# A three-part decoder layer on one core: the order of the whole program laid out instruction by instruction, with other cross-attention products

**Profiler page.** The page is one execution under the profiler, slowest core; times in us unless marked ns, Lnnn a source line. Parts: engine busy times, 40 slices in busy tenths (PEclk is TensorE's granted clock), DMA queues, the critical chain, the costliest instruction groups (busy, mean ns, idle before and its releaser), DMA issues.

```text
span 206.7 us, 5997 instructions
## 1 busy us (share of the span) xinstructions
PE 198.4 (96%) x2417; PEld 188.4 (91%) x2417; DVE 161.3 (78%) x407; ACT 134.7 (65%) x268; POOL 86.5 (42%) x174
## 2 busy tenths in 40 slices
PE   7799998999999999999999999999999999999992
PEld 5598788999999899999998999999989999999992
DVE  1879599679679797998794993744899999997764
ACT  3557847757857858579578564246897977556440
POOL 3495864091081081363010010104789466663420
PEclk9999999999999999999999999999999999999999
DMA  5977594111211212211211100000000011020112
GB/s 182 382 250 199 161 343 111 32 42 35 44 32 35 46 37 46 59 21 35 54 32 36 45 3 0 3 0 0 3 2 0 0 54 51 14 92 0 55 51 101
DMA packets 14204, 13.89 MB, mean 67 GB/s; under 512 B 1888, under 2 KB 12768, under 8 KB 14048
## 3 DMA queue, kind: packets, MB, share of 16 engines
q1 hardware_dynamic: 13888, 13.39, 22.4%
q10 hardware_dynamic: 288, 0.12, 0.3%
HBM read 7.34 MB, written 2.10 MB: 46 GB/s over the span
## 4 chain that ended last, share of the span: by engine, by line
PE 84%; DVE 8%; ACT 3%; DMA 2%; issue 1%; DVEq 1%; SPq 0%; ACTq 0%
PE g_bank L1206 16%; PE g_bank L1192 11%; PE u_bank L1192 8%; PE u_bank L1178 6%; PE u_bank L1240 6%; PE c_bank L1206 4%; PE c_bank L1288 4%; PE o_bank L1255 4%; PE g_bank L1255 4%; PE u_bank L1231 3%; PE u_bank L1206 3%; PE g_bank L1275 2%; DVE probs L815 2%; DVE rowmax L813 2%; PE o_bank L1206 2%; DMA wqkv_raw<-in_w_qkv_dram 2%
## 5 line engine op out<-in xcount | busy, mean ns | idle before, releaser
L300 POOL TENSOR_TENSOR ve<-mv,ln_eps 128x2 f32<-128x2 f32 x16 | 3.1, 195 | 78.5 <-DVE mv L790 78.5
L493 ACT ACTIVATE probs<-probs 128x512 f32<-128x512 f32 x32 | 20.2, 630 | 17.2 <-DVE probs L815 16.7
L815 DVE TENSOR_TENSOR probs<-u_bank,rowmax 128x512 f32<-128x512 f32 x32 | 22.1, 692 | 1.1
L813 DVE TENSOR_REDUCE rowmax<-u_bank 128x8 f32<-128x512 f32 x32 | 21.6, 676 | 0.9 <-PE u_bank L1231 0.9
L501 ACT ACTIVATE probsT<-u_bank 128x512 f32<-128x512 f32 x32 | 18.5, 596 | 4.7 <-PE u_bank L1240 4.7
L1240 PE MATMUL u_bank<-first_sb,probs 128*128 128x128 f32 x128 | 18.7, 275 | 1.2 <-ACT probs L493 1.2
L1240 PEld LDWEIGHTS u_bank<-first_sb,probs 128*128 128x128 f32 x128 | 14.4, 141 | 2.2 <-ACT probs L493 1.8
L787 DVE BATCH_NORM_STATS2 bn<-x_all 128x6 f32<-128x256 f32 x32 | 12.0, 417 | 4.8 <-DMA x_all<-in_x_dram 4.5
L497 ACT ACTIVATE u_bank<-mask_full 128x512 f32<-128x512 f32 x28 | 15.2, 614 | 0.0
L391 POOL TENSOR_TENSOR x_all<-x_all,wqkv_raw 128x512 f32<-128x512 f32 x7 | 9.3, 1336 | 11.5 <-DVE x_all L955 6.7
L1192 PE MATMUL g_bank<-hT_hi,wqkv_hi 128*128 128x256 f32 x64 | 11.5, 301 | 0.4 <-ACT hT_hi L470 0.3
(11 more groups left out here) (284 smaller groups left out, 615.6 us busy)
## 6 DMA issues: line engine op xcount, KB each, us to landing
v_pairs<-v_tok SPq DMA_DIRECT2D x32, 68.0 KB, 2.2
v_all<-in_ctx_dram SPq DMA_DIRECT2D x1, 2048.0 KB, 9.9
k_two<-kT SPq DMA_DIRECT2D x56, 32.0 KB, 2.0
out_dram<-x_all SPq DMA_DIRECT2D x7, 256.0 KB, 2.1
x_all<-in_x_dram SPq DMA_DIRECT2D x1, 1280.0 KB, 10.0
w_raw<-in_weights_dram SPq DMA_DIRECT2D x1, 1032.0 KB, 6.1
x_all<-in_x_dram SPq DMA_DIRECT2D x3, 256.0 KB, 4.7
wqkv_raw<-in_w_qkv_dram SPq DMA_DIRECT2D x3, 256.0 KB, 4.1
```

The lines of the kernel that those rows point to most:

```text
L493: act.activation(p[:, :, :, :], p[:, :, :, :], ACT.Exp, scale=ATT_SCALE).then_inc(exp_sb, 1)
L813: dve.tensor_reduce(rowmax[:, j, :], bank, AX_X, ALU.max).then_inc(max_sb, 1)
L815: dve.tensor_tensor(probs[j][:, :, :, :].rearrange("p u h k -> p (u h) k"), bank, rowmax[:, j, :].unsqueeze(2).broadcast_to([P, TPC * KT * ...
```

**Timings so far.**

| what | value |
|---|---|
| time, median of 3 runs | 208.46 us (208.46 to 208.47) |
| profiled execution: its own time, and its span | 208.48 us, 206.7 us |
| busy PE, PE weight loads, DVE, ACT, POOL | 198.4, 188.4, 161.3, 134.7, 86.5 us |
| PE busy in 0 to 15, 15 to 30 and 30 to 50 us | 15.00, 13.89, 19.27 us |
| PE busy in 50 to 90 and 110 to 200 us | all of it but 0.01 us |
| PE busy in 200 to 207 us | 2.81 us |
| granted TensorE clock, mean over the run | 0.998 |

**Computes.**

```python
x = x + attn(_layernorm(x), W_qkv, b_qkv, W_out, b_out)  # 16 heads, causal, windows of 64
x = x + xattn(_layernorm(x), ctx, ctx, Wh, wg_w, wo_w, gamma, beta)
x = x + ffn(_layernorm(x), W_up, W_down, W_gate, W_expert)

# xattn, heads of 128
Q, K, V = xh @ Wh, kh @ Wh, vh @ Wh                       # kh = vh = context
scores = einsum('bshe,bthe->bhst', Q, K) / sqrt(hd)
masked = scores * Dn                                      # decay mask
A = maximum(abs(masked.sum(axis=0)), 1.0)                 # summed over all 16 sequences
O = einsum('hst,bthe->bshe', A, V)
Y = (O - mu) / sqrt(var + eps) * gamma + beta
return relu(x @ wg_w) * Y @ wo_w

# ffn
shared = relu(x @ W_up.T) @ W_down.T
rw = softmax(top2(x @ W_gate.T)); moe = rw.sum() * (x @ W_expert)
return shared + moe
```

**Change tried.** All engines now get one written-out list of instructions for the whole program instead of `attention(i)`, with many waits left out that other waits imply. In it:

- The Gram matrix is multiplied into the context for all 8 chunks (`cross_keys`), at full precision. `cross_queries` and the split of the Gram matrix are gone; the normalized x is kept at full precision for all chunks (`xF`).
- Gate products take two chunks at once: 512 columns instead of 256. Their split operand is made from `xF` for two chunks, by POOL for pairs 0 to 2, and by ACT and DVE for pair 3.
- The keys of chunk 0 go from PSUM into `k_two` directly, one half by DVE and one by ACT, without the copy in `kT`. DVE normalizes chunk 0 before it splits the first weights, and the scores of chunk 0 stand before the value products of chunk 0 on PE.
- At the end the expert product of chunk 7 and its addition to x come before the last down projection, which is done, added and stored by halves of one sequence.
- The context is loaded in two transfers, and the loads stand in another order.

```diff
-            def cross_queries(c, bank, lo=None):
-                srcT = x1nT_of(c)
-                for gn, xn in ((0, 0), (1, 0), (0, 1)):
...
-                        last = pe.matmul(bank[:, h * TOK:(h + 1) * TOK], gram[gn][:, h, :], srcT[xn][:, h, :],
-                                         start=(gn == xn == h == 0), stop=(xn == 1), skip_group_check=True)
+            def cross_keys(c, bank):
+                for h in range(KT):
+                    last = pe.matmul(bank[:, h * TOK:(h + 1) * TOK], gram_sb[:, h, :], v_all[:, c, h, :],
+                                     start=(h == 0), stop=True, skip_group_check=True)
+                last.then_inc(kp_ps, 1)
...
+            def gate_products(f, bank):
+                for wn, sn in ((0, 0), (1, 0), (0, 1)):
+                    for k in range(KT):
+                        last = pe.matmul(bank[:, :], wg[wn][:, k, f * P:(f + 1) * P], gp[sn][:, k, :],
+                                         start=(wn == sn == k == 0), stop=(sn == 1 and k == KT - 1),
+                                         skip_group_check=True)
+                last.then_inc(w_ps, 1)
...
+            def first_keys(bank):
+                for h in range(2):
+                    last = dve.tensor_scalar(k_two[:, 0, h, :], bank[:, 0:TOK], bqk_sb[:, KT:KT + 1],
+                                             parity[:, h:h + 1], ALU.add, ALU.mult)
+                last.then_inc(keys0_sb, 1)
...
+            pe.wait_ge(hT_hi, 1)
+            pe.wait_ge(wqkv_lo, 1)
+            features(((g_bank[0], 0), (o_bank, 0)), wqkv, D, hT, k_ps, (hT_lo, 1))
+            features(both(g_bank[1]), wqkv, 0, hT, q_ps)
+            pe.wait_ge(keys0_sb, 1)
+            pe.wait_ge(ld_const, 16)
+            gram_product(g_bank[0])
+            pe.wait_ge(hnd_sb, 4)
+            pe.wait_ge(keys1_sb, 1)
+            turn(o_bank, hn, hT_ps)
+            pe.wait_ge(q_sb, 1)
+            scores()
...
+            tokens(both(g_bank[0]), hT, wqkv, D, 2 * D, v_ps)
+            pe.wait_ge(ld_ctx0, 16)
+            cross_keys(0, g_bank[1])
...
+            pool.wait_ge(xf_sb, 2)
+            gp_hi(0)
...
+            hn_out(6)
+            pool.wait_ge(ag2, 6)
+            norm2(2)
+            pool.wait_ge(gpp_hi, 1)
+            gp_lo(pool, 0, gpp_lo)
...
+            pe.wait_ge(gpp_lo, 1)
+            gate_products(0, o_bank)
...
-            pe.wait_ge(uT_hi, 8)
-            tokens(both(c_bank), uT[1], wdn, D, 0, dn_ps, (uT_lo, 8))
+            pe.wait_ge(uT_lo, 8)
+            tokens([(o_bank, 0), (u_bank[3], 0)], uT[1], wdn, D, 0, dn_ps, of=(0,))
+            tokens([(o_bank, 0), (u_bank[3], 0)], uT[1], wdn, D, 0, dn_ps, of=(1,))
...
-            add_down(7, c_bank)
-            dve.wait_ge(dn_sb, 8)
-            add_experts(7, (u_bank[1], g_bank[0]))
+            add_last_down(0, o_bank)
+            dve.wait_ge(dn_ps, 9)
+            add_last_down(1, u_bank[3])
```

More of the change, by code:

```diff
@@ L184, in bass_decoder_layer_kernel @@
[L184 to L191, removed]
@@ new lines, in _ @@
+            spread_keys(4)
+            sp.wait_ge(pv_ps, 8)
+            spread_values(4)
+            sp.wait_ge(k_sb, 5)
+            spread_keys(5)
+            sp.wait_ge(k_sb, 6)
+            spread_keys(6)
+            sp.wait_ge(pv_ps, 10)
+            spread_values(5)
+            sp.wait_ge(pv_ps, 12)
+            spread_values(6)
+            sp.wait_ge(k_sb, 7)
+            spread_keys(7)
+            sp.wait_ge(vt_sb, 8)
+            spread_values(7)
+            sp.wait_ge(out_sb, 1)
@@ L287, in _ @@
+            store(0)
+            sp.wait_ge(out_sb, 2)
+            store(1)
+            sp.wait_ge(out_sb, 3)
+            store(2)
+            sp.wait_ge(out_sb, 4)
+            store(3)
+            sp.wait_ge(out_sb, 5)
+            store(4)
+            sp.wait_ge(out_sb, 6)
+            store(5)
+            sp.wait_ge(dn_sb, 7)
+            store(6)
+            sp.wait_ge(last_sb, 1)
+            store_half(0)
+            sp.wait_ge(last_sb, 2)
+            store_half(1)
             sp.wait_ge(st_out, 16 * (NC - 1 + TPC))
@@ new lines, in _ @@
+            pool.wait_ge(ag1, 2)
+            norm1(0)
+            pool.wait_ge(ld_const, 16)
+            pool.wait_ge(hnd_sb, 2)
+            add_bias(0)
+            pool.wait_ge(ag1, 4)
+            norm1(1)
+            pool.wait_ge(hnd_sb, 4)
+            add_bias(1)
+            pool.wait_ge(ag1, 6)
+            norm1(2)
+            pool.wait_ge(ps1, 3)
+            pool.wait_ge(nm1, 1)
+            pool.wait_ge(hT_ps, 2)
+            hn_out(2)
+            lay_bv()
+            pool.wait_ge(hnp_sb, 2)
@@ new lines, in _ @@
+            add_bias(2)
+            pool.wait_ge(ag1, 8)
+            norm1(3)
+            pool.wait_ge(ld_w, 16)
+            split_later(0)
+            pool.wait_ge(hT_ps, 3)
+            pool.wait_ge(ps1, 4)
+            pool.wait_ge(nm1, 2)
+            hn_out(3)
+            pool.wait_ge(ld_wag, 16)
+            split_wag(0)
+            split_later(1)
+            split_later(2)
+            pool.wait_ge(hnp_sb, 4)
+            add_bias(3)
+            pool.wait_ge(ag1, 10)
+            norm1(4)
@@ new lines, in _ @@
+            split_later(3)
+            pool.wait_ge(hT_ps, 4)
+            pool.wait_ge(ps1, 5)
+            pool.wait_ge(nm1, 3)
+            hn_out(4)
+            pool.wait_ge(ag1, 12)
+            pool.wait_ge(hnp_sb, 6)
+            norm1(5)
+            add_bias(4)
+            split_wag(1)
+            split_later(4)
+            pool.wait_ge(ag2, 2)
+            norm2(0)
+            split_later(5)
+            pool.wait_ge(hT_ps, 5)
+            pool.wait_ge(ps1, 6)
+            pool.wait_ge(nm1, 4)
@@ L394, in _ @@
+            pool.wait_ge(nm1, 6)
+            pool.wait_ge(hT_ps, 7)
+            hn_out(7)
+            pool.wait_ge(ag2, 8)
+            norm2(3)
+            add_bias(6)
+            pool.wait_ge(xf_sb, 4)
+            gp_hi(1)
+            pool.wait_ge(ag2, 10)
+            norm2(4)
+            pool.wait_ge(gpp_hi, 2)
+            gp_lo(pool, 1, gpp_lo)
+            add_bias(7)
+            pool.wait_ge(ag2, 12)
+            norm2(5)
+            pool.wait_ge(ag2, 14)
             norm2(6)
+            pool.wait_ge(ag2, 16)
@@ new lines, in _ @@
+            lay_mask(0)
+            act.wait_ge(k_ps, 2)
+            k_out(1, g_bank[1])
+            act.wait_ge(sub_sb, 3)
+            exps(2)
+            act.wait_ge(sub_sb, 4)
+            exps(3)
+            act.wait_ge(pT_ps, 2)
+            probsT_out(1)
+            act.wait_ge(q_ps, 2)
+            q_out(1, o_bank)
+            act.wait_ge(pT_ps, 3)
+            probsT_out(2)
+            act.wait_ge(pT_ps, 4)
+            probsT_out(3)
+            act.wait_ge(pT_sb, 3)
+            lay_mask(2)
@@ new lines, in _ @@
+            act.wait_ge(pT_ps, 8)
+            probsT_out(3)
+            act.wait_ge(pT_sb, 8)
+            lay_mask(3)
+            lay_mask(2)
+            act.wait_ge(vt_sb, 3)
+            lay_mask(0)
+            act.wait_ge(x1_sb, 1)
+            lay_mask(1)
+            act.wait_ge(kp_ps, 3)
+            copy_out(g_bank[0], kp[2], kp_sb)
+            act.wait_ge(sub_sb, 9)
+            exps(0)
+            act.wait_ge(k_ps, 4)
+            k_out(3, g_bank[1])
+            act.wait_ge(sub_sb, 10)
@@ new lines, in _ @@
+            exps(1)
+            act.wait_ge(pT_ps, 9)
+            probsT_out(0)
+            copy_out(o_bank, attT[0][:, :, :], attT_hi)
+            act.wait_ge(sub_sb, 11)
+            exps(2)
+            act.wait_ge(pT_ps, 10)
+            probsT_out(1)
+            act.wait_ge(pT_sb, 9)
+            lay_mask(0)
+            q_out(3, g_bank[0])
+            act.wait_ge(sub_sb, 12)
+            exps(3)
+            act.wait_ge(v_ps, 4)
+            copy_out(g_bank[1], hT[0][:, :, :], hT_hi)
@@ new lines, in _ @@
+            probsT_out(2)
+            act.wait_ge(pT_sb, 11)
+            lay_mask(2)
+            act.wait_ge(pT_ps, 12)
+            probsT_out(3)
+            act.wait_ge(pT_sb, 12)
+            lay_mask(3)
+            act.wait_ge(x1_sb, 2)
+            lay_mask(1)
+            act.wait_ge(k_ps, 5)
+            act.wait_ge(kh_dma, 384)
+            k_out(4, g_bank[0])
+            act.wait_ge(x1nT_ps, 1)
+            copy_out(g_bank[0], xF[:, :, 0, :], xf_sb)
+            act.wait_ge(sub_sb, 13)
@@ new lines, in _ @@
+            exps(0)
+            act.wait_ge(q_ps, 5)
+            q_out(4, o_bank)
+            act.wait_ge(sub_sb, 14)
+            exps(1)
+            act.wait_ge(pT_ps, 13)
+            probsT_out(0)
+            act.wait_ge(sub_sb, 15)
+            exps(2)
+            act.wait_ge(pT_ps, 14)
+            probsT_out(1)
+            act.wait_ge(sub_sb, 16)
+            exps(3)
+            copy_out(g_bank[1], attT[0][:, :, :], attT_hi)
+            act.wait_ge(pT_ps, 15)
+            probsT_out(2)
@@ new lines, in _ @@
+            exps(0)
+            act.wait_ge(attT_ps, 4)
```

(300 more changed lines are left out.)

1797 lines of the change are left out of this document (932 added, 865 removed).

**Outcome.** New time over old: 1.0984, so slower.

The changed kernel takes 229.03 us (median of 4 runs, 227.96 to 230.11), the kernel before 208.47 us beside it; the ratio is 1.0984, with a 95% interval of 1.0964 to 1.1004. The forecast was 204.3 us. A median takes in all executions of a kernel; a ratio leaves out those that took over 1.5% longer than the fastest of the same kernel.

A forecast was written before the change was run, and what follows sets the result against it. TensorE's work was taken to bound about 37 to 203 us, VectorE's softmax chain the start, additions and the store the end; 208.46 - 0.4 - 0.6 - 1 - 2 - 0.6, plus 0.4 for stalls, gave 204.3 us (201.3 to 208.0).

The forecast's parts named there:

- That TensorE has no long wait from 37 to 203 us: Middle of the kernel: TensorE never waits for long, so only less matrix work or a denser order can shorten it.
- the 0.4 us that the forecast allowed for new stalls: Allowance added to the sum for new stalls, raising the forecast from about 203.9 to 204.3 us.
- That the scores of chunk 0 ahead of its values let the softmax of chunk 1 begin 3 us sooner: Start: VectorE's softmax work of chunk 1, begun at 28.02 us before, could begin 3 us sooner; 2 us expected to stay.
- That the first products begin 1 us sooner: Start: chunk 0's normalization no longer behind the 0.69 us weight split, and a shorter key path; about 1 us.
- The arithmetic terms: Cross keys at 0.87 us instead of cross queries at 0.92, 0.4 us over seven chunks; double-width gate products, 0.6 us in all.
- The end: End of the kernel: one addition of 0.65 us becomes a half behind the last product, saving 0.6 us.
- The slow way that was named: GpSimd's gate-operand split makes TensorE wait some 2.5 us for each of three pairs: about 211 us; slower overall given 0.13.

**Why the prediction was wrong.**

**The main cause.** The new order makes SyncE's queue the bottleneck at the start and between chunks 5 and 6. SyncE spreads keys and values over partitions with twelve small transfers a chunk, and it issues one in about 0.6 us: 5.1 us for the eight of the keys (6.8 us ahead of the second standstill), 2.6 us for the four of the values, and 2 us more until they land. In the new order the values of chunk 0 are issued behind the keys of chunk 1 and land at 29.0 us, and those of chunk 5 behind the keys of chunk 6, at 105.7 us. TensorE stood still for 5.8 us and 5.7 us, and then ran at a granted clock of 0.50 (1.2 GHz) for some 4 and 8 us. Exchanging these two pairs in SyncE's list alone brought the kernel from 229.03 to 219.95 us, 9.1 of the 20.6 us that were lost. The same exchange the other way round, in the kernel before, where besides only one load of weights moved back, cost 11.7 us (220.24 us), or 9.9 us by the ratio of the times.

**That TensorE has no long wait from 37 to 203 us** was read rightly from the kernel before, and wrongly taken to hold for the new order. A queue that was always in time says nothing about its slack; here one exchange used it up. On this reading rested the 0.4 us that the forecast allowed for new stalls: TensorE's idle time grew by 12.2 us, and the slow products behind the stalls cost 8.1 us more.

**That the scores of chunk 0 ahead of its values let the softmax of chunk 1 begin 3 us sooner** is the other step that failed. It followed TensorE and VectorE alone and left out SyncE's queue. Scores did come earlier, but VectorE then finished the values of chunk 0 only behind the whole softmax, at 19.70 us instead of 13.33, and from there SyncE needs 8 us for values and keys together. The softmax of chunk 1 began at 34.40 us, not at 25. With the value products put back ahead of the scores, beside the right order of transfers, the kernel took 216.76 us instead of 219.95.

**That the first products begin 1 us sooner** came to 0.3 us (8.43 us instead of 8.74). The forecast had the normalization of chunk 0 wait for VectorE's split of the weights, which ended at 6.48 us before; but it also needs the scaling factors that GpSimd finished at 6.28 us before and at 6.26 us now. With the split out of the way it began at 6.29 us, 0.2 us sooner.

**The arithmetic terms** were right in kind and small: 0.87 us for cross keys as computed, and 1.39 us for a chunk's gate, hence 0.04 us saved a chunk and 0.3 us in all where 0.6 was estimated.

**The end** gave more than the 0.6 us forecast: the span ends 2.6 us after the last product (227.0 - 224.4), while before it ended 3.9 us after it (206.7 - 202.8). It could not show beside 20 us.

**The slow way that was named**, GpSimd's split of the gate operand for two chunks, was the wrong one, though it is real. TensorE never waited for the split itself. The split cost 2.0 us by another road: while GpSimd ran it, two VectorE normalizations took 3.52 us instead of 0.7, and TensorE waited for them. In a kernel with the transfers already put right, starting the split later took the pair down to 0.73 us and that wait away; the time went from 215.34 to 213.62 us, a step that lies within the spread of the times. The Trainium skill, page "SBUF — State Buffer", section "SBUF: two separate sides", describes a port pair that GpSimd and some VectorE operations share as an exclusive lock: whichever starts first keeps it for its whole instruction, and the other waits. The trace agrees: GpSimd's copy starts 0.08 us ahead of VectorE's pair, which ends at 150.26 us, 0.15 us after GpSimd's subtraction.

**The clock** was not in the forecast at all. Of the 20.3 us of span 12.2 are idle time and 8.1 slow products. From the granted clock (0.50 from 29 to 33 and from 107 to 115 us, 0.57 from 47 to 51 us) I estimate that TensorE ran at the lower level for some 16 us, behind the two long standstills and one of 1.4 us ahead of 47 us; half of that is the 8.1 us. Filling the two long standstills with products on zeros kept the clock after the second one and gave 2.1 us (226.96 us), although no transfer came earlier. With all four repairs together (the order of transfers, the values of chunk 0 ahead of its scores, the keys of chunk 2 ahead of its queries, the later split) TensorE is busy for 198.4 us in the profiled execution, as before the change.

**Left open:** with the four repairs the kernel takes 213.62 us, still 5.2 us more than before. In the profiled execution (212.56 us) the rest is idle time on TensorE, 3 us more of it between 15 and 50 us; its cause was read from the trace only, and not tried. Another 1.3 us is a wait late in the second pass that the kernel before does not have. In the changed kernel's trace it follows from a second meeting of VectorE and GpSimd (start us, us):

```profile
196.25 2.58 DVE L207 TENSOR_TENSOR w_raw<-w_raw,wT_all 128x256 f32<-128x256 f32 x2
...
197.07 1.49 POOL L211 TENSOR_TENSOR wqkv_hi<-w_raw,wqkv_hi 128x512 fp32r<-128x512 f32 x1
```

One such multiplication takes 0.42 us in the median; here the pair takes 2.58 us beside two GpSimd operations, and on the chain of waits TensorE's product at 201.0 us stands behind it. This was not tried either.

**What to carry to other kernels.**

Before reordering, list for each engine, and the one that issues transfers above all, what it issues in which order and how long each issue takes; here twelve small transfers take 7.7 us of issuing, where a chunk of the first pass takes 14.3 us (between the scores of chunks 3 and 4, 61.73 to 76.03 us). A result that has to travel through such a queue should be finished before the long chain beside it, even if that chain looks critical, and transfers should be issued in the order in which they are needed. A standstill of TensorE can be dearer than its length: behind those of 5.8, 5.7 and 1.4 us the products ran at half the clock, behind one of 2.0 us they did not.

**What was not expected of the hardware.**

- One small transfer within SBUF mostly occupies SyncE for 0.59 to 0.75 us (single ones for up to 1.9 us), so that eight take 5.1 to 6.8 us to issue while each lands about 2 us after its issue. The Trainium skill, page "DMA: Bandwidth & Descriptors", section "Issuing engines are not separate DMA queues", says that issuing from several engines only saves the time of issue, "which is usually small relative to the DMA itself". Here it is not small: the issue of the eight takes at least two and a half times as long as the landing of one.
- A standstill of 5.8 us was followed by a granted clock of 0.50. In the kernel with products on zeros in the standstills the clock held at full through the second one, but after the first it fell between 31 and 32 us (0.73 in that stretch, 0.50 in the next), although the 45 products had filled all but 2.0 us of waiting.
- VectorE's normalization of 256 elements, 0.41 us in the median, stretched to 3.52 us for two while GpSimd worked on 1024 elements per partition.
